# Second gate computed pair by pair inside the cross attention, row factors on GpSimd, and one value per place in the inverse table

**Profiler page.** How to read it: one execution, slowest core, us unless ns; L and a number is a source line. 1 busy time by engine, 2 the same in 40 slices (tenths; PEclk the granted TensorE clock), 3 DMA queues, 4 the chain that set the end, 5 groups by cost and what they waited for, 6 DMA issues and landing times. The chain is left out here.

```text
span 1049.8 us, 16982 instructions
## 1 busy us (share of the span) xinstructions
PE 840.5 (80%) x4784; PEld 680.7 (65%) x4784; DVE 652.2 (62%) x1842; ACT 398.9 (38%) x1078; POOL 368.6 (35%) x398
## 2 busy tenths in 40 slices
PE   0775777724889987999934999992399999999995
PEld 0544434312535556999923888881399999999995
DVE  5884888896658795876645888856633343343331
ACT  2431121104853324666613555531143434434331
POOL 7673000000112226766325453200443443444421
PEclk9997555556999999999965999996599999999998
DMA  7004122411262003655734665116511111111100
GB/s 232 12 21 106 34 59 49 61 31 35 95 271 116 1 1 88 183 175 169 152 109 128 221 236 186 61 41 250 173 31 34 42 37 37 42 36 37 40 18 21
DMA packets 61726, 96.38 MB, mean 92 GB/s; under 512 B 18671, under 2 KB 50096, under 8 KB 60426
## 3 DMA queue, kind: packets, MB, share of 16 engines
q1 hardware_dynamic: 37543, 61.60, 17.9%
q0 software_dynamic: 10688, 29.27, 10.1%
q10 hardware_dynamic: 13408, 4.47, 1.9%
HBM read 63.81 MB, written 28.66 MB: 88 GB/s over the span
## 5 line engine op out<-in xcount | busy, mean ns | idle before, releaser
L1923 PEld LDWEIGHTS f_bank<-f_xT,ctx_sb 128*128 128x128 f32 x1248 | 146.9, 194 | 4.1 <-issue 2.2
L1923 PE MATMUL f_bank<-f_xT,ctx_sb 128*128 128x128 f32 x1248 | 147.4, 277 | 1.6 <-ACT f_xT L1858 1.6
L1938 PE MATMUL f_bank<-f_w,ctx_sb 128*128 x624 | 141.0, 379 | 0.0
L1938 PEld LDWEIGHTS f_bank<-f_w,ctx_sb 128*128 128x128 f32 x624 | 115.6, 190 | 14.1
L2046 DVE TENSOR_TENSOR xres<-f_bank,f_b 128x256 f32<-128x256 f32 x39 | 16.6, 425 | 168.7 <-PE f_bank L1938 168.7
L1376 POOL DMA_INDIRECT rows<-ys,slot x64 | 65.3, 1021 | 88.2 <-DVE xres L1556 44.6
L1858 ACT ACTIVATE f_xT<-f_bank,f_lgb 128x128 f32<-128x128 f32 x78 | 31.6, 454 | 168.2 <-PE f_bank L1911 168.2
L1814 POOL DMA_INDIRECT out<-xres,f_row_out x39 | 39.0, 1000 | 156.3 <-DVE xres L2049 156.3
L1077 PEld LDWEIGHTS e_bank<-e_buf,e_xT 128*128 128x128 f32 x640 | 76.2, 195 | 1.0
L1077 PE MATMUL e_bank<-e_buf,e_xT 128*128 128x128 f32 x640 | 76.4, 279 | 0.0
L847 POOL DMA_INDIRECT rows<-xn,e_gidx x56 | 55.0, 982 | 26.0 <-issue 14.0
(11 more groups left out here) (356 smaller groups left out, 1786.4 us busy)
## 6 DMA issues: line engine op xcount, KB each, us to landing
ys<-e_arena SPq DMA_DIRECT2D x20, 512.0 KB, 3.5
l_w<-in_l_w SPq DMA_DIRECT2D x8, 1024.0 KB, 10.4
f_w<-in_l_w SPq DMA_DIRECT2D x4, 2048.0 KB, 16.3
xres<-in_x SPq DMA_DIRECT2D x4, 1024.0 KB, 9.5
e_w<-in_w SPq DMA_DIRECT2D x1, 4096.0 KB, 13.9
xr<-xres SPq DMA_DIRECT2D x8, 512.0 KB, 3.6
xn<-rows SPq DMA_DIRECT2D x6, 512.0 KB, 2.9
e_w<-in_w SPq DMA_DIRECT2D x1, 2048.0 KB, 17.6
```

The costliest lines, as they stand in the source:

```text
L1923: ins = pe.matmul(bank[4 * u + f // 4][:, (f % 4) * P:(f % 4 + 1) * P], w1_now[:, kb, f * P:(f + 1) * P], xT[u][:, kb, :], start=(kb == 0) ...
L1938: ins = pe.matmul(bank[4 * u + RES][:, 0:D], hT[u][:, f, :], flat2(flat2b(w2[:, f:f + 1, bass.ds(e, 1), :])), start=(f == 0), stop=(f == F ...
```

**Timings so far.**

| what | value |
|---|---|
| time, median of 3 runs | 1056.2 us (1051.04 to 1056.79) |
| profiled execution: own time, span | 1051.59 us, 1049.8 us |
| TensorE busy | 840.5 us (80%) |
| VectorE busy | 652.2 us (62%) |
| ScalarE busy | 398.9 us (38%) |
| GpSimd busy | 368.6 us (35%) |
| mean granted TensorE clock | 0.873 |

**Reference program.**

```python
# x: (16, 256, 256), ctx: (16, 77, 256)
x = x + _L1_xattn_ref(_layernorm(x), ctx, ...)       # third layer
x = x + _L1_ffn_ref(_layernorm(x), centroids, ...)   # fourth layer

def _L1_ffn_ref(x, centroids, ln_g, ln_b, w1, b1, w2, b2):   # 8 experts, 256 -> 1024 -> 256
    aff = x @ centroids.T
    assign = jnp.argmax(aff, axis=1)                 # the second gate: one expert for each token
    order = jnp.argsort(assign)
    xs, es = x[order], assign[order]
    alpha = sigmoid(aff[order, es])
    for e in range(nE):
        h = relu(_layernorm(xs, ln_g[e], ln_b[e]) @ w1[e].T + b1[e])
        ye = xs + h @ w2[e].T + b2[e]
        y = y + jnp.where((es == e)[:, None], ye, 0.0)
    return (alpha * y + (1.0 - alpha) * xs)[argsort(order)]
```

**Change tried.**

- In the cross attention VectorE gets a function `gate`. At the end of each half from the second on it computes, for the 4 tiles of the pair before, the affinities and the one-hot choice: 11 small operations on 4 x 8 values a partition, each waiting for the one before. The last pair's gate follows the last statistics. The affinities aren't scaled by each row's own factor ahead of the choice any more; the maximum is scaled later.
- The clearing of the first expert layer's semaphores (`gone_sems`) by SyncE goes from the end of the cross attention to its beginning.
- In the last layer the choice is thus known when the block begins, and the rank products start at once. VectorE keeps the moments, four reciprocals and the slots; the other operations for the factors (19 small ones) go to GpSimd, and VectorE's reciprocals are put between the one-hot operations. `side` is complete after the third of four `low_bits`.
- The inverse table holds one value for each slot, 128 x tile + place + an offset, shifted left by 16 bits so that it is a bfloat16 number. Before, it held two (place and tile), made by one VectorE and one GpSimd operation.

```diff
@@ phase_xattn, SyncE
             scores_in(0)
+            for old in k["gone_sems"]:
+                sp.sem_clear(old)
...
                 rows_out(p)
-            for old in k["gone_sems"]:
-                sp.sem_clear(old)
@@ phase_xattn, VectorE
+            def gate(p0, p1):
+                part, n = slice(p0 * TPP, p1 * TPP), (p1 - p0) * TPP
+                aff, oh = gscore[:, part, 0:E1], gscore[:, part, E1:2 * E1]
+                t3 = rstd[:, 0:n * E1].rearrange("p (t e) -> p t e", e=E1)
+                t1 = nmr[:, 0:n]
+                off, std = mean3[:, part], std3[:, part]
...
+                dve.wait_ge(q["gsc"], 2 * p1)
+                dve.wait_ge(q["fst"], p1 * TPP)
+                gate_chain(dve.tensor_tensor(off, off, st6[:, part, 1], ALU.subtract))
+                gate_chain(dve.tensor_tensor(off, off, st6[:, part, 4], ALU.subtract))
+                gate_chain(dve.tensor_tensor(oh, oh, wide(std), ALU.mult))
+                gate_chain(dve.tensor_tensor(aff, aff, oh, ALU.add))
+                gate_chain(dve.scalar_tensor_tensor(t3, wide(off), 0.5, cwsum[...], ALU.mult, ALU.mult))
+                gate_chain(dve.tensor_tensor(aff, aff, t3, ALU.add))
+                pick_first_max(dve, gate_chain, oh, std, aff, rev1[:, :], t3, t1, E1, n)
...
                     if u == 0:
                         final_stats(p - 1, 1)
-
+                if p:
+                    gate(p - 1, p)
...
                 final_stats(NP - 1, u)
+            gate(NP - 1, NP)
@@ phase_moe1, GpSimd
+            def refined(n):
+                pool.wait_ge(q["recip"], n)
+                step(pool.tensor_tensor(tt, ve, tt, ALU.mult))
+                step(pool.tensor_tensor(tt, tt, t0, ALU.add))
+                step(pool.tensor_scalar(tt, tt, 0.5, None, ALU.mult))
+
+            refined(1)
+            pool.wait_ge(q["recip"], 2)
...                          # ten steps: variance of the second norm, alpha, means, rs1, nm1
+            refined(3)
+            pool.wait_ge(q["recip"], 4)
+            step(pool.tensor_tensor(rs2, rstd[:, :], t0, ALU.mult))
+            step(pool.tensor_tensor(nm2, shift, t0, ALU.mult))
+            pool.wait_ge(q["exp2"], 1)
+            step(pool.tensor_scalar(alpha, alpha, 1.0, None, ALU.add))
@@ phase_moe1, VectorE
+            dve.engine_nop().then_inc(q["mask"], 1)
             k["moments"](chain, dve)
-            k["rstd_steps"](dve, chain, q["var"], q["root"])
...                          # the factors, the affinities and pick_first_max on all 32 tiles go
+            k["variances"](dve, q["var"])
+            dve.wait_ge(q["root"], 1)
+            dve.reciprocal(tt, t0).then_inc(q["recip"], 1)
             assign_slots(...)
+            dve.wait_ge(q["part"], REFINED)
+            dve.reciprocal(rstd[:, :], tt).then_inc(q["recip"], 1)
...
+            chain(dve.tensor_scalar(place[:, :], place[:, :], 16, None, ALU.logical_shift_left))
             dve.wait_ge(k["s_xr"], 16 * (B // 2))
             dve.tensor_tensor(hi_hot, ..., ALU.is_equal).then_inc(q["hot_e"], 1)
+            dve.tensor_tensor(hi_hot, hi_hot, place[:, :].bitcast(F32)..., ALU.mult).then_inc(q["hot_p"], 1)
+            dve.wait_ge(q["root2"], 1)
+            dve.reciprocal(tt, t0).then_inc(q["recip"], 1)
             low_bits(0)
-            dve.tensor_scalar(hi_pt[:, 0, :, :], hi_hot, place_p[:, :], None, ALU.mult).then_inc(q["hot_p"], 1)
+            low_bits(1)
+            dve.wait_ge(q["part"], REFINED2)
+            dve.reciprocal(t0, tt).then_inc(q["recip"], 1)
+            low_bits(2)
+            dve.wait_ge(q["part"], ALL_PARTS)
+            dve.reciprocal(side[:, :, 4], alpha).then_inc(q["side"], 1)
+            low_bits(3)
```

More of the change, by code:

```diff
@@ L35 @@
 assert RPL * (LANES - 1) == C
+PLACE0 = 127 * P
 C_ID, C_TRI, C_ONE, C_IOTA = 0, 128, 256, 384
@@ L84, with pick_first_max @@
 SLOT1 = 2 * D + SIDE
-def pick_first_max(dve, chain, oh, top, v, rev, t3, t1, ne):
+def pick_first_max(dve, chain, oh, top, v, rev, t3, t1, ne, nt=NT):
     def wide(ap):
-        return ap.unsqueeze(2).to_broadcast([P, NT, ne])
+        return ap.unsqueeze(2).to_broadcast([P, nt, ne])
     chain(dve.tensor_reduce(top, v, AX.X, ALU.max))
     chain(dve.tensor_tensor(t3, v, wide(top), ALU.is_ge))
-    chain(dve.tensor_tensor(t3, t3, rev.unsqueeze(1).to_broadcast([P, NT, ne]), ALU.mult))
+    chain(dve.tensor_tensor(t3, t3, rev.unsqueeze(1).to_broadcast([P, nt, ne]), ALU.mult))
     chain(dve.tensor_reduce(t1, t3, AX.X, ALU.min))
-    chain(dve.tensor_tensor(oh, rev.unsqueeze(1).to_broadcast([P, NT, ne]), wide(t1), ALU.is_equal))
+    chain(dve.tensor_tensor(oh, rev.unsqueeze(1).to_broadcast([P, nt, ne]), wide(t1), ALU.is_equal))
 def assign_slots(dve, chain, r, ohs, slots, ne, rank_ps, tot_ps, s_mask, s_rank):
@@ L267, in build @@
         cwsum = sb(late, "l1_cwsum", [P, E1])
+        rev1 = sb(late, "l1_rev", [P, E1])
         s_xr = sem("s_xr")
@@ L1321, in phase_xattn @@
         names = ("c0 cb st ln var root xn tp hcT sim adr nmx exp rs att attT attE rowm gmn erow es bcol bcs hcb "
-                 "wp hq pr out add fst nmr gsc").split()
+                 "wp hq pr out add fst nmr gsc gate").split()
         q = {n: sem("a_" + n) for n in names}
         s_pad = sem("a_pad")
-        gscore, mean3, std3 = k["gscore"], k["mean3"], k["std3"]
+        gscore, mean3, std3, cwsum, rev1 = k["gscore"], k["mean3"], k["std3"], k["cwsum"], k["rev1"]
+        rstd, nmr = k["rstd"], k["nmr"]
         G_END = 3 * KD * 2 * E1
@@ L1603, in final_stats, with wide @@
                     dve.bn_stats(st6[:, b * TPB + i, :], xres[:, b * TPB + i, :]).then_inc(q["fst"], 1)
+            gate_chain = Chain(dve, q["gate"])
+            def gate(p0, p1):
[4 more added lines that the diff above has]
+                off, std = mean3[:, part], std3[:, part]
+                def wide(ap):
+                    return ap.unsqueeze(2).to_broadcast([P, n, E1])
+                dve.wait_ge(q["gsc"], 2 * p1)
[4 more added lines that the diff above has]
+                gate_chain(dve.tensor_tensor(aff, aff, oh, ALU.add))
+                gate_chain(dve.scalar_tensor_tensor(t3, wide(off), 0.5, cwsum[:, :].unsqueeze(1).to_broadcast([P, n, E1]), ALU.mult, ALU.mult))
+                gate_chain(dve.tensor_tensor(aff, aff, t3, ALU.add))
+                pick_first_max(dve, gate_chain, oh, std, aff, rev1[:, :], t3, t1, E1, n)
             def half(p):
@@ L1672, in half @@
                         final_stats(p - 1, 1)
+                if p:
+                    gate(p - 1, p)
+            gate_chain(dve.tensor_scalar(rev1[:, :], cst[:, C_IOTA:C_IOTA + E1], float(-E1), None, ALU.add))
             dve.memset(cval[64:P, :, :], 0.0).then_inc(s_pad, 1)
@@ L1712, in phase_moe1 @@
         side = sb(ctx, "f_side", [P, NT, SIDE])
-        place_p, place_t = sb(ctx, "f_place_p", [P, 1]), sb(ctx, "f_place_t", [P, NT])
+        place = sb(ctx, "f_place", [P, NT], U32)
         spare = sb(ctx, "f_spare", [P, NTL1])
         vacant = sb(ctx, "f_vacant", [P, NTL1])
-        holder = sb(ctx, "f_holder", [P, NTL1])
+        holder = sb(ctx, "f_holder", [P, NTL1], I32)
         row_in = sb(ctx, "f_row_in", [P, NTL1], U32)
@@ L1724, in phase_moe1 @@
         hT = [arena[:, KD * F1 + F1 * u:KD * F1 + F1 * (u + 1)].rearrange("p (f n) -> p f n", f=FB) for u in range(U1)]
-        big = [arena[:, 256 * i:256 * i + 256].rearrange("p (t e) -> p t e", e=NE) for i in range(4)]
-        oh, t3 = big[0], big[1]
+        big = [arena[:, 256 * i:256 * i + 256].rearrange("p (t e) -> p t e", e=NE) for i in range(3)]
+        t3 = big[0]
         lo_hot = arena[:, 2048:4096].bitcast(BF16).rearrange("p (j n) -> p j n", n=P)
         HI = NT * NTL1 // 2
-        hi_mem = flat_x[:, RING * SLOT1:RING * SLOT1 + 3 * HI]
+        hi_mem = flat_x[:, RING * SLOT1:RING * SLOT1 + HI]
         hi_hot = hi_mem[:, 0:HI].bitcast(BF16).rearrange("p (j n) -> p j n", n=NTL1)
[L1733 to L1736, removed]
+        oh, top = k["gscore"][:, :, NE:2 * NE], k["std3"][:, :]
         sm = sb(ctx, "f_sm", [P, 8, NT])
-        top, t1, alpha = sm[:, 0, :], sm[:, 1, :], sm[:, 2, :]
+        shift, mean2, alpha = sm[:, 0, :], sm[:, 1, :], sm[:, 2, :]
         slot = sb(ctx, "f_slot", [P, NT], U32)
@@ L1742, in phase_moe1 @@
         etile = sb(ctx, "f_etile", [1, NTL1], I32)
-        r = {"totE": big[2].rearrange("p t e -> p (t e)").rearrange("p (e t) -> p e t", e=NE), "t3": t3,
-             "cum": big[3].rearrange("p t e -> p (t e)").rearrange("p (e t) -> p e t", e=NE), "sst": sb(ctx, "f_sst", [P, NE + 1])[:, :],
+        r = {"totE": big[1].rearrange("p t e -> p (t e)").rearrange("p (e t) -> p e t", e=NE), "t3": t3,
+             "cum": big[2].rearrange("p t e -> p (t e)").rearrange("p (e t) -> p e t", e=NE), "sst": sb(ctx, "f_sst", [P, NE + 1])[:, :],
              "ti": sb(ctx, "f_ti", [P, NE], I32)[:, :], "red": sm[:, 3, :],
@@ L1752, in phase_moe1 @@
         w_in, s_w2 = sem("f_w_in"), sem("f_w2_in")
```

(64 more changed lines are left out.)

**Effect.** The kernel now needs 1.2% more time.

The changed kernel takes 1067.8 us (median of 4 runs, 1065.2 to 1067.8) beside 1054.0 us of the kernel before (4 runs, 1051.0 to 1056.8): ratio 1.012, 95% interval 1.009 to 1.015. It is slower by about 13 us.

What follows compares the result with a forecast made beforehand. The prediction took TensorE to bound the cross attention, VectorE following closely, and the factors' store, hanging on the weight loads, to hold the last block. +9 - 1 - 0.5 = +7.5 us, less some slack, gave 1062.5 us, range 1053 to 1069.

Steps and rivals of the forecast that it cites:

- 9 us lost in the cross attention: Cross attention: TensorE was to stall 1.8 us in each of five halves that begin with combining the next pair, +9 us.
- about 0.5 us of slack: Cross attention: VectorE's negated maxima, done at 623.83 to 624.14, wait until TensorE turns them at 624.62.
- 1.8 us of stall in each half: Cross attention: the gate costs VectorE some 2.3 us a half; TensorE stalls 1.8 us in each of five halves.
- TensorE sets the pace: Cross attention: TensorE, busy 24.65 of 25 us, limits the stage; VectorE, busy 20.25, follows closely.
- Idle time of VectorE later in the half doesn't absorb the gate: Cross attention: VectorE's 4.75 us idle in 25 lies later, waiting for TensorE; if it absorbed the gates, about 1053.5 us.
- Five gates cost, the sixth and seventh are free: Cross attention: five gates precede combining and stall TensorE; the last two fall where VectorE has nothing to combine.
- The border, -1 us: Between blocks: with SyncE's semaphore clears moved away, the last gate ends the stage at about 717.3, -1 us.
- The last block, 0 to -1 us: Last block: some 10 us of VectorE work ahead of the table go, but the later factors' store loses the gain.
- 17 had been foreseen: Last block: the row factors were to be ready about 17 us into the block instead of 13.

**Why the prediction was right or wrong.**

The prediction was 1062.5 us, 7.5 us slower, with 1053 to 1069 as range: 9 us lost in the cross attention, 1 us gained at the border of the blocks, 0.5 us in the last block. The time rose by about 13 us to 1067.8 us. The direction and the place of the loss were right, its size was too small. The three terms measured +12.2, -0.5 and -0.8 us.

**Main cause.** The gate of each pair stands on VectorE at the end of a half of the cross attention, directly ahead of the combining of the next pair's rows and of the maxima that TensorE and ScalarE wait for. It takes 2.42 us, and the period of a half (from one product of TensorE with the attention column to that of the next half) grew from 17.60 to 20.09 us; over the five halves that also combine rows that is 12.2 us. With the gate run only once, behind the last statistics, the period was 17.60 us again and the kernel took 1057.7 us instead of 1067.8, although the single gate made the border 2.2 us longer.

**The step that failed: about 0.5 us of slack, and 1.8 us of stall in each half.** The prediction read from TensorE's busy share of 99% that TensorE sets the pace, and took the time between the end of the first maxima (624.14) and their use by TensorE (624.62) as room. Each of the five halves lost 2.4 to 2.5 us, the whole gate. Rows of the timeline that show why, of the kernel before:

```profile
614.15 1.29 DVE L1662 TENSOR_TENSOR a_prT<-a_A,a_hcT 128x512 f32<-128x512 f32 x2
...
624.18 0.36 ACT L1413 ACTIVATE a_att<-a_sim,a_nmx 128x77 f32<-128x77 f32 x1 [5.30 <-DVE a_nmx L1626]
```

And of the changed kernel:

```profile
621.68 1.29 DVE L1689 TENSOR_TENSOR a_prT<-a_A,a_hcT 128x512 f32<-128x512 f32 x2
...
641.62 1.84 PE L1531 MATMUL a_C<-a_battn,a_xn 128*128 128x1 f32 x16
```

Two distances make up the period. From the maxima to the product with the attention column it is 7.75 us in both kernels (623.83 to 631.58, and 633.87 to 641.62): here VectorE, ScalarE and TensorE hand work to one another in turn, starting with the maxima, and a late start is not made up. From VectorE's product `prT` (614.15 and 621.68), which starts 0.17 us after the product with the attention column, to the next maxima VectorE works without a wait, 9.68 us before and 12.19 after. The sums are 17.60 and 20.11 us. So the two stretches form a ring that VectorE closes, and in the kernel before it was already as long as TensorE's own work, which filled 24.65 of 25 us. TensorE did use the slack: from the end of the maxima to their use it was 0.48 us before and 0.06 after, so its idle time there grew by only 2.1 us. Yet the product with the attention column came no sooner behind the maxima. A slack at one wait is no slack of the ring when something else goes on from the same result: ScalarE's exponentials started at 624.18, 0.04 us after the end of the first maxima, and VectorE's own work went on behind the maxima without a wait until 627.5. Which of these two holds the ring there is not shown.

**Idle time of VectorE later in the half doesn't absorb the gate: right.** VectorE's waits in the period of the kernel before are 0.18, 0.64, 0.28 and 0.96 us, all of them behind 627.5; the rest of its idle time is short pauses between operations. With the gate's operations spread into the last three of these waits, one half took 18.17 us instead of 20.1. So the room was there, in another place, and the change put nothing in it. In four other halves of that kernel TensorE's granted clock fell to 1.2 GHz for some 3 us, and the period was 19.7 to 19.9 us; the kernel took 1062.2 us.

**Five gates cost, the sixth and seventh are free: right.** The period from half 6 to 7 was 17.61 us in the changed kernel, and from the last product with the attention column to the end of the last statistics it is 12.8 us in both kernels (702.17 to 715.00, and 719.41 to 732.23).

**The border, -1 us: too large.** It gave 0.5 us. The semaphore clears had filled 3.5 us between VectorE's end and the next block, but the last gate (2.4 us) and 0.6 us of waiting for the other engines filled 3.0 of it again. With the clears put back, the gap was 3.5 us again.

**The last block, 0 to -1 us: right.** The changed kernel's choice is ready before the block, and the table of indices was done 22.5 us into it instead of 29.8. Yet the first product came only 0.8 us earlier. The factors' store to HBM, for which the first fetch waits, started at 19.9 us of the block instead of 13.1 (17 had been foreseen) and lasted 8.5 us instead of 15.8: both times it landed at 28 to 29 us, some 4 to 5 us after the 8 MB of weights beside it had been loaded. With half of these loads held back until the store had landed, the store took 4.5 us, but the first fetch then took 7.0 us instead of 2.8 beside the late loads, and nothing was gained.

**Not foreseen: the clock in the first halves.** In the profiled execution of the changed kernel the granted clock rose to full (2.4 GHz) about 9 us later than in that of the kernel before, which is 4.3 us of its 16 us. In the profiles of two kernels with everything of the change but the gate's place, and of one with the semaphore clears put back, it rose early; in that of the kernel with half of the weights loaded later, whose cross attention is the changed kernel's, late. With the clears put back the clock also fell for some 3 us in two of the five halves and made each 1.6 us longer; the kernel took 1068.7 us (one run). The kernel before varies by 8.6 us from run to run (1050.2 to 1058.7), which fits such events but was not traced. How much of the measured 13 us is the clock stays open, and so does what moves it; 12.2 - 0.5 - 0.8 = 10.9 us are accounted for without it.

**What to carry to other kernels.**

Before work is moved into "idle time" of an engine in a software pipeline, follow the ring: from the operation in question through each engine that waits for it until the same operation of the next round. Extra work is free only as far as it fits into a wait that this engine has inside the ring; an engine's busy share, or the distance to the one consumer that looks tightest, doesn't tell. And before a chain of preparation is shortened, look at what else the next stage waits for: here a transfer hung on 8 MB of loads, and the table, which came 7 us earlier, was not what the stage waited for.

**What the runs showed of the hardware that was not expected.**

Five small GpSimd operations of the factors took 1.04 to 1.60 us instead of some 0.26 us while VectorE made the wide one-hot tables. Timeline of the changed kernel, GpSimd and VectorE:

```profile
744.10 0.25 POOL L1836 TENSOR_TENSOR lnt<-lnt,rstd 128x32 f32<-128x32 f32 x1
744.42 1.46 DVE L2030 TENSOR_TENSOR xres<-f_lohi,cst 128x1248 bf16<-128x1248 f32 x1
744.44 1.60 POOL L1837 TENSOR_SCALAR lnt<-lnt 128x32 f32<-128x32 f32 x1
745.91 1.46 DVE L2038 TENSOR_TENSOR xres<-xres,f_place 128x1248 bf16<-128x1248 bf16 x1
...
746.12 1.36 POOL L1838 TENSOR_TENSOR f_sm<-l_std,rstd 128x32 f32<-128x32 f32 x1
```

The operation that starts at 744.44 ends at 746.04, 0.16 us after VectorE's; the one at 746.12 ends at 747.48, 0.11 us after the next. The five took 6.4 us together, 5.1 more than at 0.26 us each, which covers the difference between the 17 us of the block at which the factors had been foreseen and the 19.9 at which they were ready. The Trainium skill's page "SBUF — State Buffer", section "Who interferes with whom", says that VectorE and GpSimd share a pair of ports as an exclusive lock, which a VectorE operation with two inputs in SBUF holds against a GpSimd operation that reads SBUF. The trace agrees: each stretched operation ends 0.1 to 0.2 us after a VectorE operation with two inputs beside it.

A store of 4096 rows of 32 bytes took 15.8, 8.5 and 4.5 us, by what was loaded beside it. The Trainium skill's page "DMA: Bandwidth & Descriptors", section "Queues, rings and completion order", says that each DMA engine goes round the queues that have work, a packet at a time. The trace of the kernel before agrees: from 739 to 742 us the engines took 79 packets of the loads (1.28 MB) and 79 of the store, and from 742 to 743 us 25 and 25. A packet of the store is one row of 32 bytes, one of the loads some 16 KB, so beside the loads the store hardly moved: 209 of its 4112 packets went before 743 us, in 11 us, and 3903 after the loads' end, in 4.4 us. In the changed kernel all 4112 went after 759 us. That is why the store, issued 13.1 or 19.9 us into the block, ended at 28.9 and 28.4 us, each time 4 to 5 us after the loads.

TensorE's granted clock fell to 1.2 GHz for some 3 us after two waits of only some 0.3 us each in four halves of the kernel with the gate in VectorE's waits, and held at 2.4 GHz through two such waits (0.26 and 0.36 us) in a fifth. It held in the profile of the changed kernel, where TensorE stood idle for 1.92 us in each of five halves, and fell after such a wait in two of five halves when the semaphore clears were put back. What makes the difference was not found.
